# Attention over 16 heads with a mixture of experts on eight cores: score units in blocks of two, banks by table

## The diff under test

The 56 units are taken in 28 blocks of two. TensorE computes in each block maxima, scores, scores, maxima, then all small jobs of the block, then the weighted values of the block's own two units (before: of the unit before). In the slot of unit u of pair j the maxima are those of unit u+3 of pair j+1 (before: u+1). Seven banks in one tensor are given out by a table instead of two rotations. One exponential and one maximum instruction read both heads' banks. An expert's low part is one instruction of another form over 1088 columns, with the unused rows zeroed. In the last pair GpSimd adds units 1 to 4 and VectorE unit 5; before VectorE added all of them. Two more key jobs and two more maxima stand ahead of the first scores.

```diff
-NR_BANKS, NW_BANKS = 5, 2
+NBANKS = 7
...
+BLOCK = 2
+CYCLE = NU
+NBLOCKS = NP * NU // BLOCK
+
+EXPERT_IN = {at: e for e, at in enumerate((9, 10, 13, 16, 17, 20, 23, 24))}
+EXPERT_LO_IN = {at + 1: e for at, e in EXPERT_IN.items()}
...
+def maxima_in(U):
+
+    j, u = unit(U + 3)
+    return (j + 1, u) if j + 1 < NP else None
...
+    for b in range(NBLOCKS):
+        first, second = BLOCK * b, BLOCK * b + 1
+        row = [(("S", *unit(first)), (2, 3)), (("S", *unit(second)), (4, 5))]
+        if maxima_in(first):
+            row.insert(0, (("M", *maxima_in(first)), (0, 1)))
+        if maxima_in(second):
+            row.append((("M", *maxima_in(second)), (0, 1)))
+        users += row
+        rows += [job for job, _ in row]
+        users += [(job, (at,)) for job, at in zip(column_jobs(b), (2, 3, 6, 4, 5))]
...
             for h in range(2):
                 act.wait_ge(row_done[h], ROW_AT[("S", j, u)] + 1)
-                act.activation(probs[0:n, U % RING, h, 0:m * SQ], r_bank(("S", j, u, h))[0:n, 0:m * SQ], ACT.Exp).then_inc(exp_done, 1)
+            act.activation(probs[0:n, U % RING, :, 0:m * SQ], two_banks(("S", j, u))[0:n, :, 0:m * SQ], ACT.Exp).then_inc(exp_done, 1)
...
-            full, tail = slice(0, 2 * HID + 2 * D), slice(2 * HID + 2 * D, WCOLS)
-            n = HT[2][1]
             act.wait_ge(we_loaded[k], WLOADS * (e // RAW + 1))
-            act.activation(w[:, 0, full], w_raw[:, k, full], ACT.Copy)
-            act.activation(w[0:n, 0, tail], w_raw[0:n, k, tail], ACT.Copy).then_inc(we_hi, 1)
+            act.wait_ge(pad_zero, 1)
+            act.activation(w[:, 0, :], w_raw[:, k, :], ACT.Copy).then_inc(we_hi, 1)
...
             for h in range(2):
                 dve.wait_ge(row_done[h], ROW_AT[("M", j, u)] + 1)
-                dve.tensor_reduce(cmax[:, j % 2, :, h, u], r_bank(("M", j, u, h)).rearrange("p (t k) -> p t k", t=QT)[:, :, 0:w], AX.X,
-                                  ALU.max).then_inc(max_done, 1)
+            dve.tensor_reduce(cmax[:, j % 2, :, :, u].rearrange("p t h -> p h t"),
+                              two_banks(("M", j, u)).rearrange("p h (t k) -> p h t k", t=QT)[:, :, :, 0:w], AX.X, ALU.max).then_inc(max_done, 1)
...
-            dve.tensor_tensor(w[:, 1, full], w_raw[:, k, full], w[:, 0, full].bitcast(F32), ALU.subtract)
-            dve.tensor_tensor(w[0:n, 1, tail], w_raw[0:n, k, tail], w[0:n, 0, tail].bitcast(F32), ALU.subtract).then_inc(we_lo, 1)
+            dve.scalar_tensor_tensor(w[:, 1, :], w_raw[:, k, :], ones[:, 0:1], w[:, 0, :].bitcast(F32), ALU.mult, ALU.subtract).then_inc(we_lo, 1)
...
+        def add_last_probabilities():
+
+            U = NU * NP - 2
+            dve.wait_ge(exp_done, U + 1)
+            dve.wait_ge(den_added, den_count(NP - 1, NU - 3))
+            dve.tensor_tensor(den[:, (NP - 1) % 2], den[:, (NP - 1) % 2], probs[:, U % RING], ALU.add).then_inc(last_added, 1)
...
+        for u in range(1, NU - 2):
+            add_probabilities(NP - 1, u)
...
+        def sum_last_probabilities():
+
+            j, U = NP - 1, NU * NP - 1
+            bank = bank_for(("den", j))
+            pe.wait_ge(last_added, 1)
...
-        for j in range(NP):
-            for u in range(NU):
-                scores(j, u)
-                if maxima_in(j, u):
-                    maxima(*maxima_in(j, u))
-                if keys_in(j, u):
-                    keys(*keys_in(j, u))
-                if u == 4 and j + 2 < NP:
-                    queries(j + 2)
-                if u == NU - 1 and j + 1 < NP:
-                    transpose_maxima(j + 1)
-                if value_group(j, u):
-                    values(*value_group(j, u))
-                if u == NU - 1 and j:
-                    project(j - 1)
-                if (j, u) == (1, 5):
+        keys(1, 2)
+        maxima(1, 1)
...
+        for b in range(NBLOCKS):
+            k, e = b % CYCLE, 2 * (b // CYCLE)
+            o, q = e + 1, e // 2 + 1
+            more_keys, more_values = e + 2 < NP, q < H // QH
+            if maxima_in(BLOCK * b):
+                maxima(*maxima_in(BLOCK * b))
+            scores(*unit(BLOCK * b))
+            scores(*unit(BLOCK * b + 1))
+            if maxima_in(BLOCK * b + 1):
+                maxima(*maxima_in(BLOCK * b + 1))
+            if k == 0:
+                keys(o, 3)
+                if more_values:
+                    values(q, 0)
+                weighted_values(e, 0)
+                weighted_values(e, 1)
+            if k == 1:
+                if more_keys:
+                    queries(e + 2)
+                    keys(e + 2, 0)
+                if more_values:
+                    values(q, 1)
+                weighted_values(e, 2)
+                weighted_values(e, 3)
+                if e:
+                    sum_probabilities(e - 1)
...
+            if k == 6:
+                if more_keys:
+                    transpose_maxima(o + 1)
+                    keys(o + 2, 2)
+                if more_values:
+                    values(q, 6)
+                project(e)
+                if b == CYCLE - 1:
                     sum_crow()
-                if u:
-                    weighted_values(j, u - 1)
-                elif j:
-                    weighted_values(j - 1, NU - 1)
-                if u == 2 and j:
-                    sum_probabilities(j - 1)
-        bank = w_for(("den", NP - 1))
-        sum_last_probabilities(bank)
-        weighted_values(NP - 1, NU - 1)
-        sum_last_unit(bank)
+                weighted_values(o, 4)
+                if b == NBLOCKS - 1:
+                    sum_last_probabilities()
+                weighted_values(o, 5)
+                weighted_values(o, 6)
```

More of the change, by code:

```diff
@@ new lines, with unit, column_jobs @@
+CYCLE = NU
+NBLOCKS = NP * NU // BLOCK
+EXPERT_IN = {at: e for e, at in enumerate((9, 10, 13, 16, 17, 20, 23, 24))}
+EXPERT_LO_IN = {at + 1: e for at, e in EXPERT_IN.items()}
+def unit(U):
+    return U // NU, U % NU
+def maxima_in(U):
+    j, u = unit(U + 3)
+    return (j + 1, u) if j + 1 < NP else None
+def column_jobs(b):
+    k, e = b % CYCLE, 2 * (b // CYCLE)
+    o, q = e + 1, e // 2 + 1
+    jobs = ([("K", o, 3), ("V", q, 0)],
+            [("q", e + 2), ("K", e + 2, 0), ("V", q, 1), ("den", e - 1)],
+            [("mT", o), ("K", e + 2, 1), ("V", q, 2)],
+            [("K", e + 2, 2), ("V", q, 3), ("V", q, 4), ("o", e - 1)],
+            [("K", e + 2, 3), ("q", o + 2), ("K", o + 2, 0), ("den", e)],
+            [("K", o + 2, 1), ("V", q, 5)],
+            [("mT", o + 1), ("K", o + 2, 2), ("V", q, 6), ("o", e)])[k]
+    limit = {"K": NP, "q": NP, "mT": NP, "den": NP, "o": NP, "V": H // QH}
+    jobs = [job for job in jobs if 0 <= job[1] < limit[job[0]]]
+    if b == CYCLE - 1:
@@ L101, in bank_order, with bank_users @@
-def bank_order():
-    jobs = list(FIRST)
-    for j in range(NP):
-        for u in range(NU):
-            jobs.append(("S", j, u))
-            if maxima_in(j, u):
[L108 to L115, removed]
[1 row of a table added]
+def bank_users():
+    users, rows, n = [], [], {"R": 0, "W": 0}
+    for job in FIRST:
+        if job[0] == "M":
+            users.append((job, (n["R"] % 4, n["R"] % 4 + 1)))
+            rows.append(job)
+            n["R"] += 2
@@ L116, in bank_order @@
         elif job in ("xnT", "bias") or job[0] == "ctx":
-            r.append(job)
-        else:
[L119 to L124, removed]
+            users.append((job, (n["R"] % 4,)))
+            n["R"] += 1
+        else:
+            users.append((job, (4 + n["W"] % 3,)))
+            n["W"] += 1
@@ new lines, in bank_users @@
+    for b in range(NBLOCKS):
[8 more added lines that the diff above has]
+        users += [(job, (at,)) for job, at in zip(column_jobs(b), (2, 3, 6, 4, 5))]
+    last, banks, earlier = {}, {}, {}
@@ L127, in build @@
+    for job, at in users:
+        banks[job] = at
+        earlier[job] = [last[k] for k in at if k in last]
+        for k in at:
+            last[k] = job
+    return banks, earlier, {job: i for i, job in enumerate(rows)}, [job for job, _ in users]
+BANKS, EARLIER, ROW_AT, ORDER = bank_users()
+V_AT = {job[1:]: i for i, job in enumerate(job for job in ORDER if job[0] == "V")}
 def build(nc, x, ctx, g_xattn, g_ffn, Wq, bq, Wk, bk, Wv, bv, Wo, bo,
@@ L240, in ffn_banks, with bank_of, two_banks @@
     def ffn_banks(k):
-        return (R[:, 0, :], R[:, 1, :], R[:, 2, :]) if k == 0 else (R[:, 3, :], R[:, 4, :], W[:, 0, :])
+        return tuple(B[:, i, :] for i in ((0, 1, 2), (3, 4, 5))[k])
     def y_bank(e):
[L246 to L252, removed]
+        return B[:, 0, :] if e == NE - 1 else (PV, B[:, 6, :])[e % 2]
+    def bank_of(key):
+        return B[:, BANKS[key][0], :]
+    def two_banks(key):
+        return B[:, BANKS[key][0]:BANKS[key][0] + 2, :]
     def den_count(j, u):
-        return max(u, 1) if j == NP - 1 else (NU - 1) * j + max(u, 1)
+        return (NU - 1) * j + max(u, 1)
     def freed_by(key):
@@ L261, in freed_by @@
         if kind == "S":
```

(207 more changed lines are left out.)

164 lines of the change are left out of this document (59 added, 105 removed), and 2 rows, old and new, of the table FIRST.

## What the kernel has to compute

```python
x = x + tanh(g_xattn) * attention(layernorm(x), ctx)        # 16 heads of 64, x: 256x128, ctx: 1601x128 for each core
x = x + tanh(g_ffn) * ffn(layernorm(x))                     # shared expert and 7 routed ones, 128 -> 352 -> 128

# attention
q = xn @ Wq + bq;  k = ctx @ Wk + bk;  v = ctx @ Wv + bv
scores = (q / 8) @ k^T                                      # 16 x 256 x 1601
out = softmax(scores) @ v @ Wo + bo
# ffn
probs = sigmoid(x @ Wr * routing_bias); top 2 of 7, scaled to sum 1
y = expert_shared(x) + sum_e weight_e * expert_e(x),   expert(x) = (silu(x @ wg) * (x @ wu)) @ wd
```

## The kernel as it stood

| what | value |
|---|---|
| time, median of 3 runs | 245.42 us |
| the profiled execution: its time, its span on the slowest core | 245.57 us, 243.7 us |
| spans of the eight cores | 241.1 to 243.7 us |
| TensorE matmul busy | 228.5 us (94%) |
| VectorE, ScalarE, GpSimd busy | 171.9, 129.2, 124.2 us |
| TensorE busy in 30 to 195 us (165 us) | 162.4 us |
| VectorE busy in 110 to 140 us (30 us) | 25.6 us |
| GpSimd, VectorE: one addition of 128x1024 probabilities | 2.41, 1.23 us |
| expert weights, low part 128x960 on VectorE | 2.57 us, 7 times |
| granted TensorE clock, 30 to 195 us | 1.00 |

### Profiler output for the unedited kernel

One profiled execution on the slowest core, in us unless ns is written; L12 is line 12 of the kernel. 1 busy time (PEld: TensorE's weight loads), 2 busy tenths in 40 slices (PEclk: granted clock), 3 DMA queues, 4 the chain that ended last, 5 costly groups with the idle time before them and its releaser, 6 DMA issues.

```text
span 243.7 us, 5401 instructions; the slowest of 8 cores (241.1 to 243.7 us)
## 1 busy us (share of the span) xinstructions
PE 228.5 (94%) x2034; PEld 173.7 (71%) x2034; DVE 171.9 (71%) x314; ACT 129.2 (53%) x264; POOL 124.2 (51%) x91
## 2 busy tenths in 40 slices
PE   4898899999989999999999999999999995999994
PEld 3777678667757776677677776776675663899994
DVE  2389764465685499859976997799664485369875
ACT  2454565465446646675467656674543550076763
POOL 4389047799872677276836673775589000100000
PEclk9999999999999999999999999999999999799999
DMA  5571000000042021302130303000000000000000
GB/s 121 157 205 24 1 0 3 4 0 0 4 111 69 0 58 33 86 6 69 24 91 0 87 6 89 3 3 0 3 0 4 0 3 0 0 3 1 3 0 22
DMA packets 9016, 7.87 MB, mean 32 GB/s; under 512 B 1478, under 2 KB 8224, under 8 KB 8992
## 3 DMA queue, kind: packets, MB, share of 16 engines
q1 hardware_dynamic: 8656, 7.39, 12.1%
q10 hardware_dynamic: 336, 0.14, 0.2%
HBM read 7.39 MB, written 0.13 MB: 31 GB/s over the span
## 4 chain that ended last, share of the span: by engine, by line
PE 83%; DVE 8%; DMA 2%; issue 2%; ACT 2%; ACTq 1%; DVEq 0%
PE PV L1021 20%; PE W L909 16%; PE R L1005 14%; PE R L999 9%; PE R L1163 6%; PE R L975 5%; DVE cmax L632 3%; DMA brow<-in_L_xattn_bk 2%; PE W L1057 2%; PE PV L1068 2%; PE PV L1195 2%; DVE mrow L645 1%; PE W L1195 1%; PE W L1032 1%; PE W L1163 1%
## 5 line engine op out<-in xcount | busy, mean ns | idle before, releaser
L483 ACT ACTIVATE probs<-R 128x512 f32<-128x512 f32 (+1 forms) x112 | 57.4, 563 | 69.5 <-PE R L1005 58.1
L632 DVE TENSOR_REDUCE cmax<-R 128x2 f32<-128x512 f32 (+1 forms) x112 | 65.2, 627 | 31.0 <-PE R L975 31.0
L396 POOL TENSOR_TENSOR den<-den,probs 128x1024 f32<-128x1024 f32 x28 | 67.5, 2410 | 25.4 <-ACT probs L483 24.9
L1021 PE MATMUL PV<-probs,vs 128*64 128x256 f32 (+1 forms) x416 | 57.2, 392 | 0.2 <-ACT o_raw L490 0.2
L1005 PE MATMUL R<-qT,kT 64*128 64x256 f32 (+1 forms) x624 | 45.7, 276 | 0.0
L1005 PEld LDWEIGHTS R<-qT,kT 64*128 64x128 f32 (+1 forms) x624 | 43.6, 181 | 2.1
L1021 PEld LDWEIGHTS PV<-probs,vs 128*64 128x64 f32 (+1 forms) x416 | 25.1, 136 | 17.7 <-ACT probs L483 5.8
L393 POOL TENSOR_TENSOR den<-probs 128x1024 f32<-128x1024 f32 x7 | 16.6, 2378 | 30.1 <-ACT probs L483 30.1
L909 PE MATMUL W<-ctxT,wk_s 128*128 128x512 f32 (+1 forms) x96 | 27.8, 399 | 0.4 <-DVE kT L625 0.4
L999 PE MATMUL R<-mrow,ones_r 64*128 64x512 f32 (+1 forms) x112 | 26.6, 471 | 0.0
L909 PE MATMUL W<-wv_s,ctxT 128*128 128x256 f32 (+1 forms) x156 | 24.3, 289 | 1.1 <-DVE kT L625 0.7
(11 more groups left out here) (141 smaller groups left out, 256.8 us busy)
## 6 DMA issues: line engine op xcount, KB each, us to landing
w_raw<-in_L_ffn_routed_gate SPq DMA_DIRECT2D x7, 176.0 KB, 2.4
w_raw<-in_L_ffn_routed_up SPq DMA_DIRECT2D x7, 176.0 KB, 2.5
w_raw<-in_L_ffn_routed_down SPq DMA_DIRECT2D x14, 64.0 KB, 2.6
ctx_raw<-in_ctx SPq DMA_DIRECT2D x3, 256.0 KB, 5.9
wo<-in_L_xattn_Wo SPq DMA_DIRECT2D x2, 256.0 KB, 8.6
wq_raw<-in_L_xattn_Wq SPq DMA_DIRECT2D x1, 448.0 KB, 4.5
wk_raw<-in_L_xattn_Wk SPq DMA_DIRECT2D x1, 448.0 KB, 5.3
wv_raw<-in_L_xattn_Wv SPq DMA_DIRECT2D x1, 384.0 KB, 7.6
```

Of the source, the lines that this page charges most:

```text
L396: pool.tensor_tensor(den[:, j % 2], den[:, j % 2], probs[:, U % RING], ALU.add).then_inc(den_added, 1)
L483: act.activation(probs[0:n, U % RING, h, 0:m * SQ], r_bank(("S", j, u, h))[0:n, 0:m * SQ], ACT.Exp).then_inc(exp_done, 1)
L632: dve.tensor_reduce(cmax[:, j % 2, :, h, u], r_bank(("M", j, u, h)).rearrange("p (t k) -> p t k", t=QT)[:, :, 0:w], AX.X, ALU.max).then_in ...
L1021: last = pe.matmul(PV[half_rows(h), 0:SQ], vs[0:w, q % 2, t0 + i, 2 * (j % 2) + h, :], probs[0:w, U % RING, h, i * SQ:(i + 1) * SQ], start ...
```

## A guess before measuring

TensorE was taken to bound the attention stage, busy 162.4 of 165 us. 245.4 - 9.2 (switches) - 2.0 (idle) + 1.6 (end) + 1.0 (VectorE, late banks) = 236.8 us, range 233.3 to 241.0.

## Timing with the edit

The kernel now needs 1.3% more time.

The changed kernel takes 248.45 us (median of 8 runs, 248.10 to 249.31) against 245.39 us for the kernel before in the same runs. The ratio is 1.0132, 95% interval 1.0118 to 1.0145: it is slower by 3.1 us, where a time 8.6 us shorter had been forecast.

The account below looks back on a forecast made before the run.

Parts of the forecast that it names:

- Pairing units saves changes of kind in TensorE's stream, 0.40 us per block, 9.2 us in all: Attention blocks: pairing removes one of each switch, 0.13 + 0.15 + 0.12 = 0.40 us, over 23 blocks with other work 9.2 us.
- VectorE and late banks may cost 1 us: Where experts are split: VectorE, busy 25.6 of 30 us, may cost 1 us through banks that come late.
- Nothing at the start: Ahead of the first scores: the forecast sum held no term for this stretch.
- The end costs 1.6 us because GpSimd adds the last pair: Last pair: GpSimd's four additions of 2.41 us, then VectorE's of 1.23, put the last reciprocal about 1.6 us later.
- Two of 2.6 us of idle come back: TensorE in the attention: transposed maxima get longer slack, so 2 of the 2.6 us idle come back.
- The way to slower that the prediction named: Each block's first key job and weighted values wait behind ScalarE and VectorE, 0.5 us in 28 blocks: about 250 us; slower 0.08.

## Looking back

### Why the prediction was wrong

The prediction was 236.8 us, faster. The kernel takes 248.45 us, slower by 1.3%. The main cause is one that was priced at 1 us: both units of maxima in a block share one pair of banks, and TensorE waits 9.3 us for VectorE to empty it (no such wait before), 3.5 us of it ahead of the first scores and 5.8 us in the blocks. With VectorE's reductions cut to 32 columns the changed kernel runs at 0.968 of the kernel before instead of 1.013, and the same cut gives the kernel before nothing (1.0004). Whether the pair of banks or the order of VectorE's work is the larger part of it was not separated. In 30 to 195 us TensorE is idle for 11.7 us, where it was idle for 2.6.

1. *Pairing units saves changes of kind in TensorE's stream, 0.40 us per block, 9.2 us in all.* The mechanism was right, and the size too low. Over 28 units in the middle of the attention (14 blocks), counting for each group the time to the start of the next, scores without the waits behind them went from 27.0 to 24.5 us, weighted values from 26.3 to 24.2, and whole-array jobs from 28.8 to 24.7: 8.7 us, 0.62 per block, with 0.9 us of waits for transposed maxima among it. The Trainium skill says in "TensorEngine Tiling (Array Packing)", section Key Properties, that a change of tiling mode drains the engine. This trace agrees with that: 16 weighted-value matmuls in a row take 1.88 us against 2 x 1.01, and a unit's scores take 0.93 us against 1.04 where they no longer stand behind weighted values.

2. *VectorE and late banks may cost 1 us.* This step failed. In the same 14 blocks the scores take 5.6 us more than those 24.5, all but about 1 us of it ahead of second maxima that wait for a reduction (with the reductions cut to 32 columns it is 1.0 us). And the time from the start of the maxima to the next group grew from 8.8 to 11.2 us; with the first small job in another bank than the one that the first exponential still reads it is 10.0. That is 8.0 us lost, nearly all that was saved. The prediction had asked whether the exponentials fit behind the scores, but not whether a 1.2 us reduction fits between two maxima 1.9 us apart (1.4 with the short unit) when a reciprocal of 1.74 us with its scaling, or an expert's low part of up to 3.1 us, may stand ahead of it. The kernel before, with five banks in rotation, also had the reciprocals and the low parts on VectorE, and no such wait. "Perfetto Trace Analysis" of the Trainium skill, section Optimization Strategy, says that the same gap repeating on the engine that should be saturated can mean too little SBUF or PSUM for the next tile; the 0.87 to 0.90 us ahead of the second maxima in four blocks, at 99.8, 119.5, 146.6 and 166.2 us, are such a gap.

3. *Nothing at the start.* The prediction had no term for it, though the change puts four units of maxima ahead of the first scores. The first scores start at 31.34 instead of 27.05 us. With light reductions and the same work it is 27.96, so some 3.4 us of the 4.3 are waits for the reductions; 3.5 us of them are in the trace. Moving block 0's first maxima behind its first scores, and nothing else, brought the ratio from 1.0132 to 1.0024, and the first expert matmul came 2.3 us sooner. Behind the idle time the granted clock fell too: TensorE was busy for 0.71 us of 28 to 32 us, and in 32 to 36 us the clock was 0.60.

4. *The end costs 1.6 us because GpSimd adds the last pair.* The last reciprocal starts 6.25 us after the last scores, 2.3 us later than before (3.94). With the additions back on VectorE it is 5.32 us, and the kernel gained 0.5%, about 1.1 us. So the term was 0.9 us; the prediction had no term for the third unit of weighted values that the new order leaves behind the last scores, which is the likely rest of the 2.3; no run tests it alone.

5. *Two of 2.6 us of idle come back.* The waits for transposed maxima did go (1.6 us before, none after). But TensorE's waits for the bank of the summed probabilities and for ScalarE's exponentials took 3.9 us (1.0, and 0.7 + 2.2 us), nearly all in the last blocks, where no maxima or few jobs cover them.

The way to slower that the prediction named, first job and weighted values late behind ScalarE and VectorE by 0.5 us in each block and ending at about 250 us, came near the measured time by luck. TensorE never idled ahead of weighted values, and the bank of the first job cost 1.2 us in 14 blocks (0.16 us in a block where a key job comes first); the maxima, which it had taken as safe, cost the rest. Its sum was also at odds with itself: it assumed that the pauses were no switch costs and still took off the 9 us for them, without which it ends at 259. Changing the first job's bank, block 0's order and the last additions together brought the arrangement to 0.9937 of the kernel before, with 7.7 us of waits on reductions still in it.

### What to carry to other kernels

When a change groups work to spare one engine switches, redo the sum for each buffer: time between two users of a bank against the reader's duration plus the longest instruction that may stand ahead of it in the reader's queue. Here the kernel with five banks in rotation had no wait for a reduction, and the one with a fixed pair had 9.3 us. To price a suspected wait, shorten the reader in both kernels: here the same relief was worth nothing before the change and 4.5% after it.

### What the runs showed of the hardware

An expert's low part (128x1088, two inputs in SBUF) took VectorE 1.34 us at 103.4 us, when GpSimd had been idle since 101.4, and 3.08 us at 128.2 us, when GpSimd was adding until 130.1. VectorE and GpSimd in the changed kernel, at the first time and then at the second:

```profile
103.41 1.34 DVE L742 SCALAR_TENSOR_TENSOR w_first<-w_raw,ones,w_first 128x1088 fp32r<-128x1088 f32 x1
```

```profile
100.14 1.28 POOL L416 TENSOR_TENSOR den<-den 128x512 f32<-128x512 f32 x1
```

```profile
128.16 3.08 DVE L742 SCALAR_TENSOR_TENSOR w_spare<-w_raw,ones,w_spare 128x1088 fp32r<-128x1088 f32 x1
```

```profile
127.75 2.35 POOL L397 TENSOR_TENSOR den<-probs 128x1024 f32<-128x1024 f32 x1 [3.18 <-ACT probs L499]
```

At 191.30 us it was the other way round. VectorE's low part started 0.05 us ahead of GpSimd's addition and took 1.34 us, and the addition, of the same form as the one of 1.28 us above, took 2.43:

```profile
191.35 2.43 POOL L416 TENSOR_TENSOR den<-den 128x512 f32<-128x512 f32 x1
```

"GPSIMD Engine Reference" of the Trainium skill, section Specifications, says that GpSimd shares its SBUF interfaces with VectorE and contends with VectorE's instructions that have two SBUF inputs. These rows agree, and here the one that started second was the one that took longer. The reductions read PSUM and stay at 1.21 to 1.23 us beside GpSimd's additions. A split slowed so is one of the things that make VectorE late for the next maxima.
